# A long-convolution stage with its reflected sums, bias add, gate product and product buffers moved between engines

## What was changed

- `fold_vx` goes from Pool to DVE, one half after `conv(1)` and one after `conv(3)`; TensorE's wait for it is counted accordingly.
- The products have four buffers in place of two, used in turn by k.
- The out-projection's bias is no longer added at the eviction: it is split into two float32r rows and added by two matmuls of one row each (`ones` x `outb2`) in front of the products of each tile. `leave` goes from DVE to ACT as a plain copy.
- `times_x0` goes from DVE to Pool, behind `sums(3)`.
- In `TokenNorm`, adding epsilon and negating the mean go from Pool to DVE, so that `factors` on Pool has two operations in place of four. This class is used in other layers too.

```diff
@@ class TokenNorm
-        last.then_inc(self.mv_done, 1)
+        last.then_inc(self.aggr, 1)
+        dve.wait_ge(self.aggr, i + 1)
+        dve.tensor_scalar(self.nm[par][:, :], self.mv[par][:, :, 0], -1.0, None, ALU.mult)
+        dve.tensor_scalar(self.ve[par][:, :], self.mv[par][:, :, 1], EPS, None, ALU.add).then_inc(self.mv_done, 1)
...
-        pool.tensor_tensor(t0, var, const("eps"), ALU.add).then_inc(self.step, 1)
-        pool.wait_ge(self.step, 3 * i + 1)
-        pool.tensor_tensor(scale, t0, const("mhalf"), ALU.pow).then_inc(self.step, 1)
-        pool.wait_ge(self.step, 3 * i + 2)
-        pool.tensor_tensor(t1, mean, scale, ALU.mult).then_inc(self.step, 1)
-        pool.wait_ge(self.step, 3 * i + 3)
-        pool.tensor_tensor(self.shift[par][:, :], t1, const("mone"), ALU.mult).then_inc(self.factors_done, 1)
+        pool.tensor_tensor(scale, self.ve[par][:, :], half, ALU.pow).then_inc(self.step, 1)
+        pool.wait_ge(self.step, i + 1)
+        pool.tensor_tensor(self.shift[par][:, :], self.nm[par][:, :], scale, ALU.mult).then_inc(self.factors_done, 1)
@@ hyena, Pool
-                        m = pm[n]
+                        m = pm[2 * (k % 2) + n]
...
-            def fold_vx(p, par):
...
+            def times_x0(p, par):
+                i = 2 * p + par
+                for h in range(DH):
+                    pool.wait_ge(unfolded, 4 * i + 2 * h + 2)
+                    pool.tensor_tensor(yp[:, h, :], yp[:, h, :], x0[par][:, h, :], ALU.mult).then_inc(yv_done, 1)
...
                 do(2, lambda p, par: front.factors(pool, consts, p, par))
-                do(1, fold_vx)
                 do(0, sums(3))
+                do(0, times_x0)
@@ hyena, ACT
+            def leave(ns):
+                def stage(p, par):
+                    i = 2 * p + par
+                    wait(act, stored, 16 * i)
+                    for n in ns:
+                        act.wait_ge(out_mm, 4 * i + n + 1)
+                        act.activation(z[:, 2 * n:2 * n + 2, :], pE[n % 2][:, :].rearrange("p (t d) -> p t d", t=2),
+                                       ACT.Identity).then_inc(z_done, 1)
+                return stage
...
                 do(1, take(1))
+                do(-1, leave((0, 1)))
+                do(-1, leave((2, 3)))
                 do(1, tile(0))
@@ hyena, DVE
-                        wait(dve, half, 8 * i + 2 * k + n - 1)
+                        wait(dve, half, 8 * i + 2 * k + n - 3)
...
-                            last = dve.tensor_tensor(pm[n][:, :, part, :, :], src, k_all, ALU.mult)
+                            last = dve.tensor_tensor(pm[2 * (k % 2) + n][:, :, part, :, :], src, k_all, ALU.mult)
...
+            def fold_vx(h):
+                def stage(p, par):
+                    i = 2 * p + par
+                    dve.wait_ge(cv, cv_at(i, 2 * h + 1))
+                    if h == 0:
+
+                        wait(dve, vT_mm, 4 * i)
+                    s = vx[:, h, :].rearrange("p (s r) -> p r s", r=2)
+                    for eo in range(2):
+                        dve.tensor_tensor(fold[:, eo, h, :, :], s[:, :, 0:D], s[:, :, HALF - 1:D - 1:-1],
+                                          ALU.subtract if eo else ALU.add).then_inc(fold_done, 1)
+                return stage
...
                 do(0, products(0))
-                do(-1, leave((0, 1)))
-                do(-1, leave((2, 3)))
                 do(-1, back_stats)
                 do(1, conv(0))
                 do(0, products(1))
                 do(1, conv(1))
+                do(1, fold_vx(0))
                 do(1, conv(2))
                 do(0, products(2))
                 do(2, front_stats)
                 do(1, conv(3))
+                do(1, fold_vx(1))
                 do(0, products(3))
                 do(1, conv(4))
                 do(1, conv(5))
                 do(0, unfold)
-                do(0, times_x0)
@@ hyena, TensorE
-                        pe.wait_ge(fold_done, 4 * i + 2 * eo + 2)
+                        pe.wait_ge(fold_done, 4 * i + eo + 3)
...
+                        to = pE[n % 2][:, (t % 2) * D:(t % 2 + 1) * D]
+                        for x in range(2):
+                            pe.matmul(to, ones[:, :], outb2[:, x, :], start=x == 0, stop=False)
                         for h in range(DH):
-                            mm = pe.matmul(pE[n % 2][:, (t % 2) * D:(t % 2 + 1) * D], yp[:, h, t * P:(t + 1) * P], wo[:, h, :],
-                                           start=h == 0, stop=h == DH - 1)
+                            mm = pe.matmul(to, yp[:, h, t * P:(t + 1) * P], wo[:, h, :], start=False,
+                                           stop=h == DH - 1)
```

More of the change, by code:

```diff
@@ L233, in __init__ @@
         self.mv = [ph.sb(f"{name}_mv{b}", [P, tiles, 2]) for b in range(2)]
-        self.tmp = [ph.sb(f"{name}_tmp{b}", [P, 2, tiles]) for b in range(2)]
+        self.ve = [ph.sb(f"{name}_ve{b}", [P, tiles]) for b in range(2)]
+        self.nm = [ph.sb(f"{name}_nm{b}", [P, tiles]) for b in range(2)]
         self.scale = [ph.sb(f"{name}_scale{b}", [P, tiles]) for b in range(2)]
@@ L238, in __init__ @@
         self.st_done = ph.sem(f"{name}_stats")
+        self.aggr = ph.sem(f"{name}_aggr")
         self.mv_done = ph.sem(f"{name}_mv")
@@ L254, in stats @@
             last = dve.bn_aggr(self.mv[par][:, t, :], self.st[par][:, t, :])
-        last.then_inc(self.mv_done, 1)
+        last.then_inc(self.aggr, 1)
+        dve.wait_ge(self.aggr, i + 1)
+        dve.tensor_scalar(self.nm[par][:, :], self.mv[par][:, :, 0], -1.0, None, ALU.mult)
+        dve.tensor_scalar(self.ve[par][:, :], self.mv[par][:, :, 1], EPS, None, ALU.add).then_inc(self.mv_done, 1)
     def factors(self, pool, consts, p, par):
         i = 2 * p + par
-        mean, var = self.mv[par][:, :, 0], self.mv[par][:, :, 1]
-        t0, t1, scale = self.tmp[par][:, 0, :], self.tmp[par][:, 1, :], self.scale[par][:, :]
-        const = lambda name: consts[name][:, 0:1].broadcast_to([P, self.tiles])
+        scale = self.scale[par][:, :]
+        half = consts["mhalf"][:, 0:1].broadcast_to([P, self.tiles])
         pool.wait_ge(self.mv_done, i + 1)
         wait(pool, self.done, i - 1)
-        pool.tensor_tensor(t0, var, const("eps"), ALU.add).then_inc(self.step, 1)
-        pool.wait_ge(self.step, 3 * i + 1)
-        pool.tensor_tensor(scale, t0, const("mhalf"), ALU.pow).then_inc(self.step, 1)
-        pool.wait_ge(self.step, 3 * i + 2)
-        pool.tensor_tensor(t1, mean, scale, ALU.mult).then_inc(self.step, 1)
-        pool.wait_ge(self.step, 3 * i + 3)
-        pool.tensor_tensor(self.shift[par][:, :], t1, const("mone"), ALU.mult).then_inc(self.factors_done, 1)
+        pool.tensor_tensor(scale, self.ve[par][:, :], half, ALU.pow).then_inc(self.step, 1)
+        pool.wait_ge(self.step, i + 1)
+        pool.tensor_tensor(self.shift[par][:, :], self.nm[par][:, :], scale, ALU.mult).then_inc(self.factors_done, 1)
     def apply(self, act, out, x, p, par):
@@ L2119, in hyena @@
         sbias = ph.sb("sbias", [P, IT])
-        outb = ph.sb("outb", [P, D])
+        outb = ph.sb("outb", [1, D])
+        outb2 = ph.sb("outb2", [1, 2, D], F32R)
+        ones = ph.sb("ones", [1, P], F32R)
         long_filter(nc, consts, (grid, ks),
                     [(inb[:, :], in_b), (sw[:, :, :].rearrange("p a b -> p (a b)"), sw_d), (sbias[:, :], sb_d),
-                     (outb[:, :], outb_d.unsqueeze(0).broadcast_to([P, D])),
+                     (outb[:, :], outb_d.unsqueeze(0)),
                      (grid[:, :, :, :].rearrange("p x a b -> p (x a b)"), grid_d),
@@ L2138, in hyena @@
         zeros = ph.sb("zeros", [1, P + BLK], F32R)
-        pm = [ph.sb(f"pm{n}", [P, 2, 2, 2, D]) for n in range(2)]
+        pm = [ph.sb(f"pm{n}", [P, 2, 2, 2, D]) for n in range(4)]
         yf = [ph.sb(f"yf{b}", [P, 2, 2, D]) for b in range(2)]
@@ L2154, in hyena @@
         turned = ph.sem("turned")
-        padded = ph.sem("padded")
+        padded, outb_hi = ph.sem("padded"), ph.sem("outb_hi")
         hf_done = ph.sem("hf")
@@ L2328, in body @@
                 do(0, keep_anti)
+            act.activation(outb2[:, 0, :], outb[:, :], ACT.Identity).then_inc(outb_hi, 1)
             act.wait_ge(padded, 1)
@@ L2391, in unfold @@
                                       ALU.subtract).then_inc(unfolded, 1)
[L2393 to L2407, removed]
             def back_stats(p, par):
@@ L2428, in body @@
                 do(0, unfold)
-                do(0, times_x0)
             dve.memset(zeros[:, :].bitcast(F32), 0.0)
+            dve.memset(ones[:, :].bitcast(F32), 1.0)
+            dve.wait_ge(outb_hi, 1)
+            dve.tensor_tensor(outb2[:, 1, :], outb[:, :], outb2[:, 0, :].bitcast(F32), ALU.subtract)
             dve.memset(up[0][:, 0:2], 0.0)
```

## The program it belongs to

```python
up = einsum('bld,de->ble', u, in_w) + in_b               # 768 channels
uc = depthwise_conv3(up, short_w) + short_b
x0, x1, v = uc[:, :D], uc[:, D:2*D], uc[:, 2*D:]
vx = v * x1
y  = irfft(rfft(vx, n=2*L) * rfft(k, n=2*L), n=2*L)[..., :L]
v  = y + vx * filt_bias
yv = (v * x0).transpose(0, 2, 1)
return einsum('bld,de->ble', yv, out_w) + out_b
```

## The kernel as it stood

| | |
|---|---|
| time before, median of 3 runs | 3374.84 us (3374.23 to 3377.23) |
| the profiled execution's own time | 3374.44 us |
| its span in the profile | 3372.7 us |
| TensorE busy | 2890.1 us (86%) |
| VectorE (DVE) busy | 1760.7 us (52%) |
| ScalarE (ACT) busy | 1469.6 us (44%) |
| GpSimd (Pool) busy | 969.4 us (29%) |

### Its profile

How to read it: one execution, slowest core, us unless ns; L and a number is a source line. 1 busy time by engine, 2 the same in 40 slices (tenths; PEclk the granted TensorE clock), 3 DMA queues, 4 the chain that set the end, 5 groups by cost and what they waited for, 6 DMA issues and landing times. The chain is left out here.

```text
span 3372.7 us, 46638 instructions
## 1 busy us (share of the span) xinstructions
PE 2890.1 (86%) x16082; PEld 2244.8 (67%) x16082; DVE 1760.7 (52%) x3432; ACT 1469.6 (44%) x2485; POOL 969.4 (29%) x823
## 2 busy tenths in 40 slices
PE   3588888874994999994999999999999688799998
PEld 1244444443773777773888888888887547688887
DVE  3577777763653666654344334443443331266765
ACT  1333333322653343434555555555555371255544
POOL 0166666673882111100010110110100120023332
PEclk9798889896997999997999999999999798899999
DMA  1111111012431111103010010110100126712220
GB/s 43 31 32 38 38 38 37 25 38 71 126 125 56 39 37 37 37 20 121 1 38 14 25 38 4 34 38 0 38 13 13 48 75 213 273 63 88 69 93 26
DMA packets 148952, 184.73 MB, mean 55 GB/s; under 512 B 7795, under 2 KB 142405, under 8 KB 143696
## 3 DMA queue, kind: packets, MB, share of 16 engines
q1 hardware_dynamic: 148816, 183.10, 16.8%
HBM read 124.36 MB, written 58.72 MB: 54 GB/s over the span
## 5 line engine op out<-in xcount | busy, mean ns | idle before, releaser
L1130 DVE TENSOR_TENSOR gl_gp_lo<-gl_g,gl_gp_hi 128x512 fp32r<-128x512 f32 x384 | 283.6, 739 | 577.3 <-ACT gl_gp_hi L1124 314.1
L1117 ACT ACTIVATE gl_g<-gl_pg,gl_b 128x512 f32<-128x512 f32 x384 | 262.0, 682 | 337.6 <-PE gl_pg L78 334.0
L76 PE MATMUL gl_pg<-gl_hp_hi,gl_w_lo 128*128 128x512 f32 x768 | 305.3, 397 | 0.0
L78 PE MATMUL gl_pg<-gl_hp_hi,gl_w_hi 128*128 128x512 f32 x768 | 304.0, 396 | 0.0
L77 PE MATMUL gl_pg<-gl_hp_lo,gl_w_hi 128*128 128x512 f32 x768 | 304.0, 396 | 0.0
L1124 ACT ACTIVATE gl_gp_hi<-gl_g 128x512 fp32r<-128x512 f32 x384 | 242.9, 632 | 12.2
L2517 PE MATMUL hy_pG<-hy_back_grid,hy_yf 128*128 128x256 f32 x512 | 141.3, 424 | 90.6 <-POOL hy_yf L2232 90.4
L870 DVE TENSOR_TENSOR la_sT<-la_pS,la_causal 128x512 f32<-128x512 f32 x256 | 158.5, 682 | 112.0 <-PE la_pS L981 112.0
L2226 POOL TENSOR_TENSOR hy_pm<-hy_pm 128x1024 f32<-128x1024 f32 x64 | 171.9, 2687 | 138.4 <-DVE hy_pm L2377 138.4
L76 PE MATMUL gl_pH<-gl_gp_hi,gl_w_lo 128*128 128x512 f32 x512 | 202.6, 396 | 0.1
L78 PE MATMUL gl_pH<-gl_gp_hi,gl_w_hi 128*128 128x512 f32 x512 | 202.5, 396 | 0.0
(11 more groups left out here) (304 smaller groups left out, 7319.3 us busy)
## 6 DMA issues: line engine op xcount, KB each, us to landing
g_tw<-expert_rows_dram SPq DMA_DIRECT2D x16, 1024.0 KB, 5.5
batch_weights<-g_mw SPq DMA_DIRECT2D x16, 1024.0 KB, 7.2
bm_raw<-batch_weights SPq DMA_DIRECT2D x16, 1024.0 KB, 7.1
hy_x<-u_dram SPq DMA_DIRECT2D x16, 512.0 KB, 6.6
hy_x<-u_dram SPq DMA_DIRECT2D x8, 1024.0 KB, 5.7
x_after<-hy_zy SPq DMA_DIRECT2D x8, 1024.0 KB, 4.4
cm_x<-x_after SPq DMA_DIRECT2D x16, 512.0 KB, 4.1
cm_x_res<-x_after SPq DMA_DIRECT2D x16, 512.0 KB, 4.8
```

Source lines behind the costliest of these rows:

```text
L76: pe.matmul(out, w_lo, x_hi, start=start, stop=False)
L78: return pe.matmul(out, w_hi, x_hi, start=False, stop=stop)
L1117: act.activation(self.g[s][:, :], self.pg[s][:, :], ACT.Gelu_apprx_tanh, bias=bias).then_inc(self.g_done, 1)
L1130: dve.tensor_tensor(self.gp[s][1][:, :], self.g[s][:, :], self.gp[s][0][:, :].bitcast(F32), ALU.subtract).then_inc(self.lo_done, 1)
```

## Expected

It took TensorE's 11.85 us idle, waiting for Pool's last sums, to set the convolution turn. Terms of -7, +2.5, +1.3 and -1.5 us net about -4.7 a turn, times eight -37 us: 3338 us, between 3306 and 3364.

## Measured

The kernel now needs 2.3% more time.

| | before | after |
|---|---|---|
| median time | 3375.41 us (3374.23 to 3377.23, 4 runs) | 3454.64 us (3453.47 to 3455.07, 4 runs) |
| span of the profiled execution | 3372.7 us | 3453.3 us |
| mean granted TensorE clock | 0.936 | 0.917 |

The kernel became slower: the ratio is 1.0232, with a 95% interval of 1.0217 to 1.0246, some 79 us. All but a few of them lie in the convolution stage: the first load of the next layer is issued at 812.5 us before and at 888.0 us after.

What follows compares the result with a forecast made beforehand.

Steps and rivals of the forecast that it cites:

- 7 us off: Last sums on Pool, convolution stage: moved fold and shorter norm factors let them begin as products come; 7 us less a turn.
- 1.5 us for a shorter idle of TensorE: Last inverse transform: after a shorter idle its eight matmuls run faster, giving back some 1.5 us a turn.
- the 2 to 3 us estimated: DVE's own fold in the convolution stage: estimated at 2 to 3 us, delaying the last products somewhat.
- plus 2.5 us a turn: Out-projection: sixteen one-row bias matmuls add 3.4 to 3.9 us, less eviction waits of about 1.1 us.
- the gate product on Pool at plus 1.3 us: Gate product before the out-projection: 2.36 us a half on Pool against 1.18 on DVE; plus 1.3 us a turn.
- The prediction's way to a slower kernel: DVE's in-order queue delays the sums as much as Pool saves; +4 us a turn, 3406 us; slower had chance 0.12.

## Review

### Why the prediction was wrong

**The main cause.** The change put two things together that are cheap apart. Moving the gate product with x0 to Pool makes TensorE wait 1.6 to 2.0 us before the out-projection of a turn (0.3 to 0.7 before); a turn is one pass of the loop over the batches, from one out-projection to the next. Within some 2 us of the start of the out-projection, TensorE's granted clock then falls from 1.00 to 0.50. The bias as one-row matmuls, two in each tile of the out-projection, then keeps it at 0.50 for the rest of the out-projection: 21.3 us in one turn, where the same instructions at the full clock took 12.0 us. With the gate product back on DVE the kernel took 3365.97 us, and with the bias matmuls spread over all 128 rows 3358.21 us; with both as in the change, 3454.64 us. The kernel before with these two parts alone added took 3485.78 us, with the one-row matmuls alone 3412.81 us (the unchanged kernel took 3381.72 and 3376.28 us on the chips of these two runs).

The one-row matmuls also have a part in the fall itself. Among the first six turns of the runs, after waits of 1.6 to 2.0 us, the clock fell in 15 of 16 out-projections with one-row matmuls and in 5 of 12 without them (bias over 128 rows, or none). After the shortest of these waits, 1.57 to 1.59 us, it fell in all four with one-row matmuls and in none of the four without.

The Trainium skill, "TensorE: Matmul & The Clock Gate", section "What's actually happening", says that the gate is set by how busy the array has been recently and that activity releases it. By the profile's busy time the trace does not bear this out: TensorE was busy 19.50 of 19.50 us with the clock at 0.50. The runs show that the rows in use make the difference: after the same kind of wait, with bias matmuls of 128 rows the clock was back some 3 us later. What the chip itself counts they do not show.

**The accounts of a turn**, means of the first six turns:

| step | us a turn | shown by |
|---|---|---|
| kernel before | 80.75 | |
| one-row bias matmuls, full clock | +3.4 | added alone to before: 84.15 |
| moved fold, shorter factors, ACT eviction, buffers | -5.7 | the change with the gate product left on DVE: 78.45 |
| gate product to Pool: longer wait | +1.3 | wait 1.96 in place of 0.66 |
| clock held down behind it | +10.6 | the rest, to 90.37 |

Times eight, 90.37 - 80.75 is 77 us, close to the 79 us measured. This is no more than a rough sum: the last turns, in which the loop runs empty, are not like the first six.

**Point by point.**

- The prediction took 7 us off because the last sums on Pool would begin as soon as their products come, and 1.5 us for a shorter idle of TensorE. The mechanism was right, the sizes too large. Counted from the third inverse transform, the sums began 6.7 us sooner (3.45 us behind it in place of 10.14), but took 10.1 us in place of 9.2, so the last inverse began 5.8 us sooner (13.56 us in place of 19.36). The idle before it fell only from 11.85 to 8.96 us, and the eight matmuls behind it still took 3.78 us. In all, the change without its bias matmuls and its moved gate product gave 5.7 us a turn. The fold on DVE cost more than the 2 to 3 us estimated: 2.26 us for one half, and the half behind `conv(3)` stands in front of the last products.
- The prediction took the bias matmuls at 0.21 to 0.25 us each, plus 2.5 us a turn after the eviction waits that they fill. At the full clock it was 3.4 us, mis-sized by about 1 us. The matmuls did take 0.21 us each; what the sum left out is that the four products behind each pair took 1.06 us, where they took 0.88 us with no bias matmuls.
- The prediction took the gate product on Pool at plus 1.3 us: the wait grew by just that.
- **The step that failed** is the sum of these last two: it priced both at the full clock and added them as if they were independent. The rows for a doubt were at hand: eight inverse matmuls after the 11.85 us wait took as long as sixteen others, which was read as the price of a long idle, and it was not asked what a shorter wait, followed by matmuls with 1 of 128 rows in use, would do. The term left out was 10.6 us a turn, larger than every term in the sum.
- The prediction's way to a slower kernel was that DVE's queue delays the last sums by as much as Pool saves. It did come out slower, but not in this way; the last sums did come earlier.

Left open: why one of the eight out-projections in the run with the two parts alone kept the full clock after a wait of 1.95 us, and why the ones with full matmuls fell in some turns and not in others after equal waits. The length of the wait does not decide it alone: with the gate product on DVE and no extra product in front of it the seventh out-projection waited 2.11 us and kept the full clock in all three kernels, the two with one-row matmuls included. There 3.6 us of forward transforms in one piece stood in front of the wait, where the other turns have transposes between shorter groups of them; no run tried what this changes. The shares of the ACT eviction and the four buffers were not taken apart.

### What to carry to other kernels

A matmul with one row in use is not only its own time: behind a wait that lets TensorE's clock fall it can hold the clock down for the rest of its stretch (here 19.5 us at 0.50), so look at the granted clock of the stretch, not at TensorE's busy time, which reads 100% there. Bias rows cost less spread over all 128 rows (here 3358 us in place of 3455 us, with one memset, one load and three shapes changed). Before moving work to a slower engine, look at who waits for its last piece: 1.3 us more of a wait cost 12 us a turn here, with the one-row matmuls behind it.

### What the runs showed of the hardware

- In the first six turns the granted clock fell after waits of 1.6 to 2.0 us behind transposes and forward transforms, in 20 of 28 out-projections, and not after 0.3 to 0.7 us, nor after 1.43 us in the run with the gate product on DVE behind an extra product. In the seventh turn it fell after 3.25 to 3.39 us and not after 2.11 us, and in the eighth it was at 0.50 after 5.54 us.
- Where it had fallen, it was back within 3 to 6 us of full matmuls, but not by the end of an out-projection with one-row matmuls in it: after equal waits of 5.54 us the kernel before took 10.0 us for its last out-projection, and with one-row matmuls of zeros added 21.9 us.
- One-row matmuls are dearer than full ones even at the full clock: the eight tiles of an out-projection took 7.17 us without bias matmuls, 9.06 us with sixteen 128-row ones and 11.97 us with sixteen one-row ones. Why a matmul of one row takes longer than one of 128 rows with the same 256 columns was not tried.
